# A decoder layer on one core: the feed-forward stage with quartered up matmuls, wide gelus, halved downs, three places for the gates, and unrolled chunks

### Which function is being tuned?

```python
def _L0_ffn_ref(x, Wm, bm, expert_emb, W1, b1, W2, b2, Wo, bo):
    H, E, K = (8, 16, 2)          # heads, experts, chosen experts; D = 256
    HD = D // H                   # 32
    I = 1024 // H                 # 128
    h = x @ Wm + bm
    t = h.reshape(bs * L_ * H, HD)
    logits = t @ expert_emb
    w = jax.nn.softmax(logits, axis=-1)
    topw, topi = jax.lax.top_k(w, K)
    hmid = jax.nn.gelu(jnp.einsum('td,edi->tei', t, W1) + b1, approximate=False)
    eo = jnp.einsum('tei,eio->teo', hmid, W2) + b2
    sel = jnp.take_along_axis(eo, topi[:, :, None], axis=1)
    comb = (sel * topw[:, :, None]).sum(axis=1)
    return comb.reshape(bs, L_, d) @ Wo + bo
x = x + _L0_ffn_ref(_layernorm(x, axis=-1), ...)      # x is (16, 256, 256)
```

### What does the change do?

- An up is four matmuls of 32 output rows instead of one of 128; two ups fill a PSUM tile of two banks, and there are two such tiles.
- A gelu takes both banks at once (1,024 columns); its output ring has 16 places instead of 8.
- A down is made in two halves of 256 columns, each half between two ups, two groups after the ups of its experts begin.
- The gates have three places instead of two; those of the next head are loaded during the present one. They are transposed at group 25 instead of 27 and stored at 26 instead of 28.
- VectorE's routing is spread, one operation a group; parts of the next chunk's projection move to the chunk before, and the closing steps of the last chunk move to earlier groups.
- All 8 chunks are written out on SyncE, GpSimd, VectorE, ScalarE and TensorE.
- Before the first chunk, ScalarE evacuates the projection before it casts W1 (the second half of it through another bank), and VectorE begins routing before it waits for that cast.

```diff
-        gb = env.sb("gb", [P, 2, G4, CH])
-        act_out = env.sb("act_out", [P, 8, CH])
+        gb = env.sb("gb", [P, 3, G4, CH])
+        act_out = env.sb("act_out", [P, 16, CH])
...
-        ps_u = [env.psum(f"u{i}") for i in range(4)]
+        ps_u = [env.psum(f"u{i}", 2) for i in range(2)]
...
-        OUT_STEPS = (16, 16, 16, 16, 20, 21, 22, 23)
+        OUT_STEPS = (8, 8, 8, 8, 11, 11, 12, 12)
+        ROUTE_STEPS = (4, 6, 8, 9, *range(10, 21), 21, 22)
...
-            def body(c, before, more):
+            def body(c):
+                before, more = c > 0, c + 1 < CHUNKS
                 for h in range(HF):
-
-                    load_gates(c, h)
+                    head = HF * c + h
+
+                    if head >= 2:
+                        sp.wait_ge(pr_ready.sem, pr_ready.at(G4 * (head - 1)))
+                    if h < HF - 1:
+                        load_gates(head + 1)
+                    elif more:
+                        sp.wait_ge(gT_stored.sem, gT_stored.at(16 * (c + 2)))
+                        load_gates(head + 1)
...
             def gelu(c, i):
-                act.wait_ge(u_ps.sem, u_ps.at(HIDDEN * c + i + 1))
-                act.wait_ge(e_ps.sem, e_ps.at(GROUPS * c + i // 4 - 1))
-                nc.scalar.activation(act_out[:, i % 8, :], ps_u[i % 4][:], ACT.Gelu,
+
+                act.wait_ge(u_ps.sem, u_ps.at(HIDDEN // 2 * c + i // 2 + 1))
+                act.wait_ge(e_ps.sem, e_ps.at(GROUPS * c + i // 4 - 3))
+                nc.scalar.activation(act_out[:, i % 16:i % 16 + 2, :], ps_u[i // 2 % 2][:], ACT.Gelu,
                                      scale=1.0 / (H_SCALE * W_SCALE)).then_inc(gelu_done.sem, 1)
...
-                pe.wait_ge(gelu_done.sem, gelu_done.at(HIDDEN * c + i - 3))
-                pe.matmul(ps_u[i % 4][:], w1[:, e, :], hx[:, h, :], start=True, stop=True).then_inc(u_ps.sem, 1)
-
-            def down(c, n):
+                if i % 2 == 0:
+                    pe.wait_ge(gelu_done.sem, gelu_done.at(HIDDEN // 2 * c + i // 2 - 1))
+                for j in range(4):
+                    rows = slice(HD * j, HD * (j + 1))
+                    ins = pe.matmul(ps_u[i // 2 % 2][rows, i % 2, :], w1[:, e, rows], hx[:, h, :], start=True, stop=True,
+                                    skip_group_check=True)
+                if i % 2 == 1:
+                    ins.then_inc(u_ps.sem, 1)
+
+            def down(c, n, part):
 
                 g = n % G4
-                pe.wait_ge(gelu_done.sem, gelu_done.at(HIDDEN * c + 4 * n + 4))
-                pe.wait_ge(pr_ready.sem, pr_ready.at(GROUPS * c + n - 1))
+                cols = slice(CH // 2 * part, CH // 2 * (part + 1))
+                if part == 0:
+                    pe.wait_ge(gelu_done.sem, gelu_done.at(HIDDEN // 2 * c + 2 * n + 2))
+                    pe.wait_ge(pr_ready.sem, pr_ready.at(GROUPS * c + n - 1))
                 for j in range(4):
-                    ins = pe.matmul(ps_e[n % 2][HD * j:HD * (j + 1), :], w2[:, 4 * g + j, :],
-                                    act_out[:, (4 * n + j) % 8, :], start=True, stop=True, skip_group_check=True)
-                ins.then_inc(e_ps.sem, 1)
+                    ins = pe.matmul(ps_e[n % 2][HD * j:HD * (j + 1), cols], w2[:, 4 * g + j, :],
+                                    act_out[:, (4 * n + j) % 16, cols], start=True, stop=True, skip_group_check=True)
+                if part == 1:
+                    ins.then_inc(e_ps.sem, 1)
...
                 for n in range(GROUPS):
-                    for i in range(4 * n, 4 * n + 4):
+                    for part in (1, 0):
+                        i, m = 4 * n + 2 * (1 - part), n - 1 - part
                         up(c, i)
-                    if n >= 1:
-                        down(c, n - 1)
-                    elif before:
-                        down(c - 1, GROUPS - 1)
+                        up(c, i + 1)
+                        if m >= 0:
+                            down(c, m, part)
+                        elif before:
+                            down(c - 1, GROUPS + m, part)
...
-            body(0, False, True)
-            with pe.Fori(1, CHUNKS - 1) as c:
-                body(c, True, True)
-            body(CHUNKS - 1, True, False)
-            down(CHUNKS - 1, GROUPS - 1)
+            for c in range(CHUNKS):
+                body(c)
+            down(CHUNKS - 1, GROUPS - 2, 1)
+            for part in range(2):
+                down(CHUNKS - 1, GROUPS - 1, part)
```

More of the change, by code:

```diff
@@ L1498, in ffn @@
         hx_loaded = [env.sem(f"hx_loaded{h}") for h in range(HF)]
-        gb_loaded = [env.sem(f"gb_loaded{i}") for i in range(2)]
+        gb_loaded = [env.sem(f"gb_loaded{i}") for i in range(3)]
         u_ps = env.sem("u_ps")
-        gelu_done = env.sem("gelu_done", 4)
-        e_ps = env.sem("e_ps", 2)
+        gelu_done = env.sem("gelu_done", 2)
+        e_ps = env.sem("e_ps", 4)
         pr_ready = env.sem("pr_ready", 8)
@@ L1641, in _ @@
             low_parts(0)
-            with pool.Fori(0, CHUNKS - 1) as c:
-                body(c, True)
-            body(CHUNKS - 1, False)
+            for c in range(CHUNKS):
+                body(c, c + 1 < CHUNKS)
         @block.vector
@@ L1704, in choose @@
[L1704 to L1711, removed]
+                if part == 0:
+                    dve.wait_ge(logits_ps.sem, logits_ps.at(c + 1))
+                    nc.vector.tensor_reduce(top[:], logits, AX, ALU.max).then_inc(top_step.sem, 1)
+                else:
+                    selected(c, 1)
+                    nc.vector.tensor_tensor(w[:], logits, wide(top[:]), ALU.subtract).then_inc(less_max.sem, 1)
@@ new lines, in softmax @@
+            def softmax(c, part):
+                if part == 0:
+                    dve.wait_ge(exp_done.sem, exp_done.at(c + 1))
+                    nc.vector.tensor_reduce(den[:], w[:], AX, ALU.add).then_inc(top_step.sem, 1)
+                    selected(c, 2)
+                    nc.vector.reciprocal(den[:], den[:]).then_inc(top_step.sem, 1)
+                else:
+                    selected(c, 3)
+                    nc.vector.tensor_tensor(w[:], w[:], wide(den[:]), ALU.mult).then_inc(top_step.sem, 1)
@@ new lines, in choose @@
+            def choose(c, n, part):
+                at = 4 + 6 * n + part
+                src = w_rest if n else w
+                selected(c, at)
+                if part == 0:
+                    nc.vector.tensor_reduce(top[:], src[:], AX, ALU.max).then_inc(top_step.sem, 1)
+                elif part == 1:
+                    nc.vector.tensor_tensor(eq[:], src[:], wide(top[:]), ALU.is_equal).then_inc(top_step.sem, 1)
+                elif part == 2:
+                    nc.vector.tensor_tensor(eq[:], eq[:], rk[:].unsqueeze(1).broadcast_to([P, G, E]), ALU.mult
+                                            ).then_inc(top_step.sem, 1)
+                elif part == 3:
+                    nc.vector.tensor_reduce(top[:], eq[:], AX, ALU.max).then_inc(top_step.sem, 1)
+                elif part == 4:
+                    nc.vector.tensor_tensor(hot[:, n], eq[:], wide(top[:]), ALU.is_equal).then_inc(top_step.sem, 1)
+                else:
@@ L1716, in choose, with make_gates, route @@
                                                    ).then_inc(top_step.sem, 1)
[L1717 to L1725, removed]
+            def make_gates(c, part):
+                selected(c, TOP - 2 + part)
+                if part == 0:
+                    nc.vector.tensor_tensor(eq[:], hot[:, 0], hot[:, 1], ALU.add).then_inc(top_step.sem, 1)
+                else:
+                    dve.wait_ge(gT_ps.sem, gT_ps.at(c))
+                    nc.vector.tensor_tensor(gates[:].rearrange("p t (h e) -> p (t h) e", e=E), eq[:], w[:], ALU.mult
+                                            ).then_inc(top_step.sem, 1)
+            def route(c, s):
+                if s < 2:
+                    less_maximum(c, s)
+                elif s < 4:
+                    softmax(c, s - 2)
+                elif s < 15:
+                    choose(c, (s - 4) // 6, (s - 4) % 6)
+                else:
+                    make_gates(c, s - 15)
             def gate(c, n):
@@ L1753, in body, with finish @@
-            def body(c, before, more, ahead):
+            def finish(c, n, part):
+                if part == 0:
+                    dve.wait_ge(y_ps.sem, y_ps.at(2 * c + n + 1))
+                    dve.wait_ge(y_stored[n].sem, y_stored[n].at(16 * c))
+                    nc.vector.tensor_tensor(y[:, n, :, :], ps_y[:].rearrange("p (t d) -> p t d", t=2), bob[:], ALU.add
+                                            ).then_inc(y_part.sem, 1)
+                else:
+                    dve.wait_ge(y_part.sem, y_part.at(2 * c + n + 1))
+                    nc.vector.tensor_tensor(y[:, n, :, :], y[:, n, :, :], X[:, bass.ds(CT_ * c + 2 * n, 2), :], ALU.add
+                                            ).then_inc(y_ready.sem, 1)
@@ L1754, in body @@
+            def body(c):
```

(90 more changed lines are left out.)

104 lines of the change are left out of this document (41 added, 63 removed).

### Where does the old version spend its time?

One profiled execution on the slowest core, in us unless ns is written; L12 is line 12 of the kernel. 1 busy time (PEld: TensorE's weight loads), 2 busy tenths in 40 slices (PEclk: granted clock), 3 DMA queues, 4 the chain that ended last, 5 costly groups with the idle time before them and its releaser, 6 DMA issues. The chain is left out here.

```text
span 1752.8 us, 37569 instructions
## 1 busy us (share of the span) xinstructions
PE 1576.4 (90%) x11424; PEld 775.6 (44%) x11424; DVE 1042.1 (59%) x1531; ACT 1160.7 (66%) x2135; POOL 715.2 (41%) x652
## 2 busy tenths in 40 slices
PE   3899999966999999999999946899999999999997
PEld 2566666532566555666556522223232222323222
DVE  6777777754666666666666534556373737373633
ACT  2566666654655655556555434898889888889884
POOL 3333333311555655555555620343333343334332
PEclk8899999996999999999999966999999999999998
DMA  6211111111423333223232224555645555546563
GB/s 211 74 38 39 39 39 36 42 52 31 80 55 67 68 64 71 54 58 77 57 78 56 55 45 107 118 130 109 140 111 131 127 124 125 130 116 135 122 139 63
DMA packets 160658, 149.58 MB, mean 85 GB/s; under 512 B 25507, under 2 KB 125619, under 8 KB 160566
## 3 DMA queue, kind: packets, MB, share of 16 engines
q1 hardware_dynamic: 154774, 142.04, 36.2%
q10 hardware_dynamic: 5792, 6.49, 1.2%
HBM read 87.42 MB, written 10.50 MB: 56 GB/s over the span
## 5 line engine op out<-in xcount | busy, mean ns | idle before, releaser
L1857 ACT ACTIVATE p_act_out<-p_ps_u 128x512 f32<-128x512 f32 x1024 | 519.5, 610 | 69.4 <-PE p_ps_u L1948 64.6
L1735 DVE SCALAR_TENSOR_TENSOR p_pr<-p_ps_e,p_b2c,p_gb 128x512 f32<-128x512 f32 x256 | 189.2, 748 | 322.2 <-PE p_ps_e L1956 245.8
L1626 POOL TENSOR_TENSOR p_half<-p_pr 128x1024 f32<-128x1024 f32 x64 | 151.3, 2363 | 380.3 <-DVE p_pr L1735 376.2
L1948 PE MATMUL p_ps_u<-p_hx,p_w 99*128 99x512 f16 x1024 | 280.2, 386 | 18.0 <-ACT p_act_out L1857 9.5
L1956 PE MATMUL p_ps_e<-p_act_out,p_w 128*32 128x512 f32 x2048 | 275.6, 611 | 20.4 <-DVE p_pr L1735 20.4
L1067 POOL TENSOR_TENSOR p_half_sum<-p_prob 128x512 f32<-128x512 f32 x128 | 162.5, 1270 | 150.2 <-ACT p_prob L1163 150.0
L995 DVE TENSOR_REDUCE p_nm<-p_ps_s 128x2 bf16<-128x1024 f32 x128 | 156.4, 1222 | 82.6 <-PE p_ps_s L1296 82.6
L1948 PEld LDWEIGHTS p_ps_u<-p_hx,p_w 99*128 99x128 f16 x1024 | 91.5, 98 | 237.7 <-ACT p_act_out L1857 163.9
L363 DVE TENSOR_REDUCE p_nm<-p_ps_s 128x4 bf16<-128x1024 f32 x128 | 157.4, 1229 | 63.8 <-PE p_ps_s L655 63.5
L1163 ACT ACTIVATE p_prob<-p_ps_t 128x1024 f32<-128x1024 f32 x128 | 130.7, 1021 | 59.7 <-PE p_ps_t L1322 59.3
L516 ACT ACTIVATE p_prob<-p_ps_t 128x1024 f32<-128x1024 f32 x128 | 130.6, 1021 | 41.0 <-PE p_ps_t L686 40.7
(11 more groups left out here) (195 smaller groups left out, 2597.0 us busy)
## 6 DMA issues: line engine op xcount, KB each, us to landing
p_gb<-gates_t SPq DMA_DIRECT2D x256, 256.0 KB, 5.7
p_ks<-p_kp SPq DMA_DIRECT2D x192, 128.0 KB, 2.4
p_qs<-p_qp SPq DMA_DIRECT2D x192, 64.0 KB, 2.1
p_qs<-p_parts SPq DMA_DIRECT2D x192, 32.0 KB, 2.0
p_hx<-h_parts SPq DMA_DIRECT2D x192, 32.0 KB, 1.9
p_ks<-p_parts SPq DMA_DIRECT2D x186, 32.0 KB, 2.0
C<-in_ctx_dram ACTq DMA_DIRECT2D x4, 1024.0 KB, 11.8
out_dram<-p_y SPq DMA_DIRECT2D x16, 256.0 KB, 2.2
```

What stands on the lines that cost most here:

```text
L1626: nc.gpsimd.tensor_tensor(half[:], pr[:, h % 2, 0:2, :], pr[:, h % 2, 2:4, :], ALU.add).then_inc(half_ready.sem, 1)
L1735: nc.vector.scalar_tensor_tensor(pr[:, h % 2, g, :], ps_e[n % 2][:], b2c[:, g:g + 1], gb[:, h % 2, g, :], ALU.add, ALU.mult).then_inc(pr_r ...
L1857: nc.scalar.activation(act_out[:, i % 8, :], ps_u[i % 4][:], ACT.Gelu, scale=1.0 / (H_SCALE * W_SCALE)).then_inc(gelu_done.sem, 1)
L1948: pe.matmul(ps_u[i % 4][:], w1[:, e, :], hx[:, h, :], start=True, stop=True).then_inc(u_ps.sem, 1)
```

### How long did it take before?

| | before |
|---|---|
| median of 3 runs | 1757.02 us |
| profiled execution, its own time | 1754.71 us |
| its span in the trace | 1752.8 us |
| TensorE busy | 1576.4 us (90%) |
| ScalarE busy | 1160.7 us (66%) |
| VectorE busy | 1042.1 us (59%) |
| GpSimd busy | 715.2 us (41%) |

### Did it help?

The edit saved 4.1% of the run time.

The kernel after takes 1681.53 us (median of 4 runs, 1677.90 to 1684.56) beside 1754.01 us of the kernel before (median of 4 runs); the ratio is 0.9589, with a 95% interval of 0.9553 to 0.9624. It is faster, by some 72 us.

The account below looks back on a forecast made before the run. TensorE was taken to set the pace within a chunk, at 1.96 us a group, with ScalarE limiting the gain. Gates 30, quartered ups 25 and earlier routing 5 made 60 us off, so 1,697 us, range 1,655 to 1,765.

Parts of the forecast that it names:

- the mechanism named for the quartered ups: Feed-forward stage, TensorE: quartered ups have the same 32-column tiles as the downs, so the two streams can run into each other.
- the sum: Feed-forward stage: 30 us from gates, 25 from quartered ups, 5 from chunk 0's earlier routing; 60 us off, so 1,697 us.
- the term for the gates: Load of gates for the next chunk's first head, 7.3 us on the chain: 4 us a chunk vanish, 30 in all.
- 0.1 us a group, 25 us in all, limited by ScalarE: Groups of ups and downs on TensorE: expected gain where quartered ups and downs run into each other.
- The bounds of 1.8 to 2.04 us a group: ScalarE's expected need a group, with two wide gelus of 0.9 to 1.02 us each.
- no more than now: ScalarE's gelus: wide ones replacing pairs of narrow ones would need no more time a group than before.
- The start: Start of the feed-forward stage: the earlier routing of chunk 0 may give 5 us.
- The strongest way to the other side: TensorE's groups: 32 unhidden weight loads add 0.65 us, 100 us lost over 256 groups, about 1,825 us; chance of slower 0.17.

### Why was the prediction right, and where its terms were not?

The forecast was 1,697 us in a range from 1,655 to 1,765, and the kernel takes 1681.5. The direction, the range and the order of the gain (60 us forecast, some 72 measured) were right, and so was the mechanism named for the quartered ups. That the sum came as near as it did is in part luck: the term for the gates was far too large, and it stood in for two gains, of the routing and of the gelus, that the sum didn't have.

**The main cause.** Ups of four 32-column matmuls have the layout of the 32-column downs, so that TensorE goes from one to the other without a stop, in the 20 of 32 groups a chunk that have no 128-column matmul after the change. With the ups alone put back to one 128-column matmul, the kernel after took 1758.6 us, 1.0075 of the kernel before, and the whole gain was gone; its plain group took 2.21 us with two pairs of layout changes, where the kernel before took 1.96 with one pair and the kernel after takes 1.84 with none. With those whole ups but only one pair of changes a group it took 1720.5 us, 0.987 of before. In the six middle chunks TensorE was busy 472.0 us before and 433.8 after, and idle 34.1 and 18.4. The Trainium skill, page "TensorEngine Tiling (Array Packing)", section "Tiling Modes", states that a change of the tiling mode drains TensorE; the trace agrees in that the changes have a price, 0.25 us a pair.

**But quartering is not a cause by itself.** Put alone into the kernel before it took 1758.5 us (1.0075), with the loops written out 1743.0 (0.998, the same as writing out the loops alone, 0.997), and with wide gelus as well 1746.1 (1.000). The traces show what used up the gain. With narrow gelus a plain group stayed at 1.96 us, since four of them take ScalarE that long, and quartered ups took 1.10 us there instead of 0.87. With wide gelus but whole downs the groups alternated between 1.84 and 2.11 us, as every second pair of ups waited for a gelu; in the kernel after, with halved downs between the pairs of ups, they keep to 1.84 (halved downs alone were not run). And 18 of the 32 groups of a chunk still had a 128-column piece (a group with a part of a projection went from 2.49 to 2.47 us), the routing came in bunches as before, and at a chunk's end TensorE stood up to 4.8 us for gates that came too late and, after the stop of 4.72 us, went on at a granted clock of 0.50. On top of the change's other parts, quartering with the interleaved halves is worth 29.7 us in the six chunks (481.9 to 452.2), all of it TensorE's busy time. The prediction had "0.1 us a group, 25 us in all, limited by ScalarE" for this. A plain group did gain 0.12 us, and ScalarE did limit it; but 29.7 us in six of eight chunks are some 40 in all (an estimate by proportion), and the term doesn't stand alone: it needs the wide gelus, which the prediction took for neutral, and by these traces the halved downs, which it counted only for their weight loads.

**The gates: sized too large.** The step "of the 7.3 us I expect 4 us a chunk to vanish, 30 us in all" took a wait of VectorE for one of TensorE. TensorE works ahead of VectorE and waited only 1.35 us at a place where VectorE waited 6.58. VectorE's wait for gates did fall, from 60.0 us to one of 12.9 at the start. But with two places, loads a head later and a later store put back into the kernel after (the transposition left early), it took 1685.7 us, 0.965 of before against 0.959: 3.2 us in the six chunks. This did not put back all of the old timing, so what all of it would cost the faster TensorE isn't known; where quartered ups and wide gelus ran with the old gates, single stops at a chunk's end took up to 4.8 us.

**What the sum left out.** The routing spread over the groups was not in it. With the routing put back into bunches of two or three operations, and the exponentials on ScalarE four groups later with it, the kernel after took 1698.6 us (0.973); TensorE's idle time in the six chunks rose from 18.4 to 32.1 us with its busy time nearly the same, and the six chunks took 17.1 us longer. Nor was the new place of the projections in the sum. It leaves six groups a chunk fewer with a 128-column piece; at 0.25 us a pair of changes that is some 9 us in the six chunks, an estimate, since it was not run alone.

**ScalarE.** The bounds of 1.8 to 2.04 us a group were right: 1.84 measured. But "no more than now" left the wide gelus without a gain. With narrow gelus the kernel after took 1697.4 us (0.972), and its plain groups 1.96 us: 13.5 us in the six chunks.

**The start** was forecast at 5 us and gave 10.7, from 59.0 to 48.3 us between the beginning of the stage and VectorE's first product.

**The strongest way to the other side** was that 32 weight loads of 20 ns would not be hidden behind two streams of 0.85 us, for 1,825 us. The streams were sized well (0.87 us for quartered ups and 0.86 for downs where nothing held them), and the loads were hidden: they rose by 56 us in the six chunks and TensorE's busy time fell by 38. Another danger was real and not seen: a loop with the longer body. With quartered ups in the looped kernel TensorE stopped 3.7 to 4.1 us at each of five turns. It did not strike since the change writes the chunks out.

The parts don't add: put back one by one, the quartering with its interleaving, the routing, the gelus and the gates cost 29.7, 17.1, 13.5 and 3.2 us in the six chunks, 63.5 together, against 53.9 gained. TensorE, ScalarE and VectorE all need close to a group's time, so each part shows only where the others are out of the way. How much of it the halved downs, the place of the projections and the earlier transposition of the gates bring each by itself stays open.

### What carries over to other kernels?

Count the changes of tile shape in TensorE's program, not only its columns: where two streams of matmuls alternate, give both the same column tile, even if the larger one then needs four times the instructions, and gather the other shapes in few places. Try such a change together with what else sits in those groups; alone it can measure as nothing, or as a loss, and still be the largest single part of the whole, as an engine that needed the same time as TensorE holds it up in its place. And before a wait is booked as a gain, look at whether the engine that sets the pace shows it too.

### What did the runs show of the hardware?

- A pair of changes between 128-column and 32-column matmuls costs 0.25 us: 1.96 and 1.97 us a group with one, 2.21 with two.
- With 512 up matmuls and as many weight loads in one turn of the loop (128 before), TensorE stopped for 3.7 to 4.1 us at each of five turns, and after one of 4.1 us ran at a granted clock of 0.53 in the next 3.3 us; written out, the six chunks were 16.3 us shorter. That the program's length is the cause was not isolated from other differences.
- An operation of VectorE with two inputs in SBUF stretched beside GpSimd: `p_hot` took 0.69 us at the least and 2.44 in the median before. One such pair in the kernel before, in which it began 0.46 us behind GpSimd's addition, on VectorE:

```profile
1380.57 2.44 DVE L1709 TENSOR_TENSOR p_hot<-p_eq,p_top 128x512 f32<-128x512 f32 x1
```

and on GpSimd:

```profile
1380.11 2.36 POOL L1626 TENSOR_TENSOR p_half<-p_pr 128x1024 f32<-128x1024 f32 x1 [8.66 <-DVE p_pr L1735]
```

The Trainium skill, page "SBUF — State Buffer", section "SBUF: two separate sides", describes a pair of ports that the two engines share as an exclusive lock; these rows agree to 0.15 us: had `p_hot` waited for the whole addition, it would have ended 0.69 us after it, and it ended 0.54 us after it. With the routing spread, its median is 0.69 us, and with the routing back in bunches in the kernel after, 1.55.
